# A transformer layer on one core: weight loads and stores placed behind the first quad's strips, FFN results normed from PSUM

### What does this kernel compute?

```python
def _L0_attn_ref(x, W_DQ, W_UQ, W_DKV, W_UK, W_UV, W_O, b_O):
    c_q = jnp.einsum('bnc,qc->bnq', x, W_DQ)
    q = jnp.einsum('bnq,dq->bnd', c_q, W_UQ)
    c_kv = jnp.einsum('bnc,kc->bnk', x, W_DKV)
    k = jnp.einsum('bnk,dk->bnd', c_kv, W_UK)
    v = jnp.einsum('bnk,dk->bnd', c_kv, W_UV)
...
    scores = jnp.einsum('bhqd,bhkd->bhqk', q, k) / SCALE
    causal = jnp.tril(jnp.ones((Nc, Nc), dtype=bool))
    scores = jnp.where(causal, scores, -jnp.inf)
    attn = jax.nn.softmax(scores, axis=-1)
    ctx = jnp.einsum('bhqk,bhkd->bhqd', attn, v)
    ctx = ctx.transpose(0, 2, 1, 3).reshape(Bc, Nc, D_OUT)
    return jnp.einsum('bnd,cd->bnc', ctx, W_O) + b_O
...
    x = fwht(x * SU_ug) / SCALE
    x_up = x @ W_up.T * (Wscale_ug[:INTER] * SCALE)
    x_gate = x @ W_gate.T * (Wscale_ug[INTER:] * SCALE)
    x = jax.nn.silu(x_gate) * x_up
    x = fwht(x * SU_dp) / SCALE
    x = x @ W_down.T * (Wscale_dp * SCALE)
...
    x = x + _layernorm(_L0_attn_ref(_layernorm(x, axis=-1), ...), axis=-1)
    x = x + _layernorm(_L0_ffn_ref(_layernorm(x, axis=-1), ...), axis=-1)
```

### What was edited?

Three things change. In the plan, four groups of loads and the first half's second block of features go behind the issue of given loads of the first keys ("k first", whose parts are quad groups), no longer behind their landing: w_down, which was loaded at the start, and the stores of the second block with the second load of queries go behind the first quad's keys; w_gate, the two vectors (Wscale_dp and b_O) and w_o go behind the last group's keys. The copy of an FFN result out of PSUM is gone: its sums and its norm read PSUM, and the norm gives the bank back. The planner's windows, slacks and caps have other values, and in the plan the operation that makes a middle part also waits for the low part two before it.

```diff
--- before.py
+++ after.py
@@ -48,36 +48,36 @@
 
 PERIOD = 205000.0
 WINDOWS = {
-    "project": [(-0.463, -0.354), (-0.309, -0.260)],
-    "values": [(-0.031, 0.257), (0.031, 0.081)],
-    "maxima": [(-0.407, 0.783), (-0.407, 0.783)],
-    "scores": [(0.004, 0.274), (0.400, 1.000)],
-    "context": [(0.173, 0.576), (0.677, 1.250)],
-    "ffn": [(0.402, 0.939), (1.052, 1.430)],
+    "project": [(-0.463, -0.354), (-0.385, -0.336)],
+    "values": [(-0.100, 0.188), (-0.122, -0.052)],
+    "maxima": [(-0.336, 0.783), (-0.336, 0.783)],
+    "scores": [(0.004, 0.290), (0.402, 1.002)],
+    "context": [(0.173, 0.576), (0.675, 1.230)],
+    "ffn": [(0.397, 0.941), (1.078, 1.468)],
 }
-SLACK = {"PE": 22.0, "ACT": 256.0, "DVE": 33.0, "Pool": 410.0, "SP": 922.0, "FFN": 60000.0}
+SLACK = {"PE": 11.0, "ACT": 164.0, "DVE": 106.0, "Pool": 512.0, "SP": 922.0, "FFN": 96000.0}
 TAIL = {"PE": 205.0, "ACT": 140.0, "DVE": 125.0, "Pool": 95.0, "SP": 100.0}
 SWITCH = 95.0
 TILES = {"pv": "128x32", "ckv": "128x64", "k": "64x128", "v": "64x128"}
-CAPS = {"sa": 2, "st": 2, "gu": 5}
+CAPS = {"sa": 2, "st": 2, "gu": 4}
 BUFFERED = ("sa", "st", "gu")
 FOLD_FROM, FOLD_STEP = -0.40, 0.02
 FIRST_LOADS = (-0.80, -0.30)
 AT_ENDS = {
...
 }
 
...
@@ -250,7 +250,7 @@
 
     kind, rest = op[0], op[1:]
     name = {"xt copy": "xt", "ckv copy": "ckv", "v copy": "v", "row": "sa", "max rest": "mt", "exp": "st",
-            "wo add": "wo", "x2t copy": "x2t", "dn copy": "dn",
+            "wo add": "wo", "x2t copy": "x2t", "out norm": "dn",
             "wq copy": "wq", "wug scale": "wug", "wd scale": "wd"}.get(kind)
     if name:
         return (name,) + rest
@@ -269,10 +269,10 @@
     if kind == "mix":
         stage, _ = rest
         return [("mix", stage - 1, sign) for sign in range(2)] if stage else [("d load",), ("signs",)]
-    if kind in ("ident load", "uq load", "kv load", "h load", "mask load", "w load", "d load"):
+    if kind in ("ident load", "uq load", "kv load", "h load", "mask load", "w load", "g load", "d load", "s load", "o load"):
         return []
-    if kind in ("g load", "s load", "o load", "wq", "ln1 sums", "signs", "minus", "wq copy", "wug", "wd", "wd scale", "wd fold"):
-        return {"g load": [("k first", 0, 0, 0)], "s load": [("k first", 0, 0, 1)], "o load": [("k first", 0, 0, 2)], "wq": [("uq load",)],
+    if kind in ("wq", "ln1 sums", "signs", "minus", "wq copy", "wug", "wd", "wd scale", "wd fold"):
+        return {"wq": [("uq load",)],
                 "ln1 sums": [("x load",) + rest], "signs": [("h load",)] + [("low", 0, 0, which, dt) for which in range(2) for dt in range(DT)],
                 "minus": [("h load",), ("ckv copy", 0, 0)], "wq copy": [("wq",)],
                 "wug": [("g load" if rest and rest[0] > 1 else "w load",), ("minus",), ("q", 0, 0, 1)],
@@ -396,18 +396,25 @@
         return [("gate",) + rest, ("gu",) + rest + (GU_PARTS - 1,)] + ([] if first else [("dn",) + before + (TC // 2 - 1, DN_PARTS - 1)])
     if kind == "dn":
         return [("up", b, a, JT - 1)] + ([("wd fold", FOLDS[1] - 1)] if first else [])
-    if kind == "dn copy":
-        other = [("add", b, a, rest[2] - 1)] if rest[2] else [] if first else [("add",) + before + (TC // 2 - 1,)]
-        return [("dn",) + rest + (DN_PARTS - 1,)] + other
     if kind == "dn sums":
-        return [("dn copy",) + rest]
+        return [("dn",) + rest + (DN_PARTS - 1,)]
     if kind == "lnf root":
         return [("dn sums",) + rest]
     if kind == "out norm":
-        return [("lnf root",) + rest]
+        other = [("add", b, a, rest[2] - 1)] if rest[2] else [] if first else [("add",) + before + (TC // 2 - 1,)]
+        return [("lnf root",) + rest] + other
     if kind == "add":
         return [("out norm",) + rest]
     raise KeyError(kind)
+
+
+def issued_behind(op):
+
+    if op[0] in ("g load", "d load", "s load", "o load"):
+        return [("k first", 0, 0, 0 if op[0] == "d load" else 2)]
+    if op[0] == "store" and op[1:3] == (0, 0) and op[4] or op == ("q load", 0, 0, 1):
+        return [("k first", 0, 0, 0)]
+    return []
 
 
 def probs_turn(op):
...
@@ -511,10 +518,17 @@
             for other in follows(op):
                 left[op] += 1
                 next_ones[other].append((op, True))
+            for other in issued_behind(op):
+                left[op] += 1
+                next_ones[other].append((op, False))
         for order in self.orders.values():
             for one, other in zip(order, order[1:]):
                 left[other] += 1
                 next_ones[one].append((other, False))
+        mids = self.orders["DVE", "mid"]
+        for one, other in zip(mids, mids[2:]):
+            left[other] += 1
+            next_ones[("low",) + one[1:]].append((other, True))
         ready = dict.fromkeys(self.due, 0.0)
         waiting = {engine: set() for engine in TAIL}
         for op in self.due:
...
@@ -937,7 +950,7 @@
                     root("lnf", slice(TC * a + 2 * p, TC * a + 2 * p + 2), 4 * n)
                 if kind == "add":
                     b, a, p = rest_
-                    pool.wait_ge(ffn_ready, turn[("out norm",) + rest_] + 1)
+                    wait_taken(pool, "dn", b, a, p)
                     tiles = xr[:, a, 2 * p:2 * p + 2, :].rearrange("p t d -> p (t d)")
                     nc.gpsimd.tensor_tensor(tiles, tiles, ffn_raw[:].rearrange("p t d -> p (t d)"), ALU.add)\
                       .then_inc(out_ready, 1)
@@ -1042,19 +1055,15 @@
                         wait_taken(act, "gu", b2, a2, (jt - 2) % JT, 1)
                     nc.scalar.activation(tanh_g[:, jt % 2], psum[place(*step)[0]][:], ACT.Tanh, scale=scales_ug[:, JT + jt:JT + jt + 1])\
                       .then_inc(tanh_ready, 1)
-                if kind == "dn copy":
+                if kind == "out norm":
                     b, a, p = rest_
                     wait_past(act, out_ready, n)
-                    nc.scalar.activation(ffn_raw[:].rearrange("p t d -> p (t d)"), src[:], ACT.Copy)\
-                      .then_inc(psum_taken[bank], 1)
-                if kind == "out norm":
-                    b, a, p = rest_
                     act.wait_ge(rooted["lnf"], 4 * (turn[("lnf root",) + rest_] + 1))
                     for i in range(2):
                         at = slice(TC * a + 2 * p + i, TC * a + 2 * p + i + 1)
-                        last = nc.scalar.activation(ffn_raw[:, i], ffn_raw[:, i], ACT.Identity,
+                        last = nc.scalar.activation(ffn_raw[:, i], src[:, D * i:D * (i + 1)], ACT.Identity,
                                                     bias=shift["lnf"][:, at], scale=rstd["lnf"][:, at])
-                    last.then_inc(ffn_ready, 1)
+                    last.then_inc(psum_taken[bank], 1)
 
         @block.vector
         def _(dve):
@@ -1220,9 +1229,9 @@
                       .then_inc(psum_taken[bank], 1)
                 if kind == "dn sums":
                     b, a, p = rest_
-                    wait_taken(dve, "dn", b, a, p)
+                    wait_filled(dve, "dn", b, a, p)
                     for i in range(2):
-                        last = moments("lnf", TC * a + 2 * p + i, ffn_raw[:, i])
+                        last = moments("lnf", TC * a + 2 * p + i, psum[place("dn", b, a, p)[0]][:, D * i:D * (i + 1)])
                     done = step_done(last)
                     dve.wait_ge(dve_done, done)
                     for i in range(2):
```

More of the change, by code:

```diff
@@ L66 @@
 AT_ENDS = {
[L67 to L74, removed]
+    ("context", 0, 0): (0.362, 0.709), ("ffn", 0, 0): (0.321, 1.202), ("project", 0, 0): (-0.225, -0.197),
+    ("scores", 0, 0): (0.419, 0.485), ("values", 0, 0): (0.577, 0.612), ("context", 0, 1): (0.466, 0.937),
+    ("ffn", 0, 1): (1.015, 1.488), ("project", 0, 1): (-0.638, -0.439), ("scores", 0, 1): (0.398, 0.999),
+    ("values", 0, 1): (0.318, 0.395), ("project", 1, 0): (-0.768, -0.459), ("project", 1, 1): (-0.451, -0.194),
+    ("context", 3, 0): (0.055, 0.254), ("ffn", 3, 0): (0.468, 1.466), ("project", 3, 0): (-0.801, -0.451),
+    ("scores", 3, 0): (0.041, 0.304), ("values", 3, 0): (0.097, 0.233), ("context", 3, 1): (0.562, 0.917),
+    ("ffn", 3, 1): (0.709, 1.250), ("project", 3, 1): (-0.564, -0.532), ("scores", 3, 1): (0.364, 0.948),
+    ("values", 3, 1): (0.253, 0.389),
 }
@@ L79 @@
     "wo": "PE", "x2t": "PE", "gu": "PE", "dn": "PE", "wq": "PE", "wug": "PE", "wd": "PE",
-    "xt copy": "ACT", "hi": "ACT", "ckv copy": "ACT", "v copy": "ACT", "exp": "ACT", "x2": "ACT", "x2t copy": "ACT", "tanh": "ACT", "dn copy": "ACT", "out norm": "ACT",
+    "xt copy": "ACT", "hi": "ACT", "ckv copy": "ACT", "v copy": "ACT", "exp": "ACT", "x2": "ACT", "x2t copy": "ACT", "tanh": "ACT", "out norm": "ACT",
     "wq copy": "ACT", "max hi": "ACT", "max cast": "ACT", "wug scale": "ACT", "wd scale": "ACT", "minus": "ACT",
@@ L213, in took @@
         "xt copy": 495, "hi": 495, "ckv copy": 280, "v copy": 495, "x2": 984,
```

(7 more changed lines are left out.)

### What did one profiled run look like?

How to read it: one execution, slowest core, us unless ns; L and a number is a source line. 1 busy time by engine, 2 the same in 40 slices (tenths; PEclk the granted TensorE clock), 3 DMA queues, 4 the chain that set the end, 5 groups by cost and what they waited for, 6 DMA issues and landing times.

```text
span 923.4 us, 13756 instructions
## 1 busy us (share of the span) xinstructions
PE 892.0 (97%) x4856; PEld 451.7 (49%) x4856; DVE 646.8 (70%) x1488; ACT 466.8 (51%) x923; POOL 231.1 (25%) x379
## 2 busy tenths in 40 slices
PE   5999999999999999999999999999999999999996
PEld 3444444445554654446544474445544465334745
DVE  4469997688867767687798685667887666662431
ACT  2345655564555165555664427564664537656221
POOL 3634332101332132232242122210231122111302
PEclk9999999999999999999999999999999999999998
DMA  8995214011210002672134101340220001000000
GB/s 239 326 277 182 59 52 138 18 35 55 63 35 1 1 25 73 196 232 77 33 101 149 35 13 35 105 136 2 65 86 2 2 1 47 1 2 1 12 11 23
DMA packets 72698, 68.05 MB, mean 74 GB/s; under 512 B 9011, under 2 KB 72115, under 8 KB 72627
## 3 DMA queue, kind: packets, MB, share of 16 engines
q1 hardware_dynamic: 72086, 66.65, 23.4%
q10 hardware_dynamic: 544, 0.52, 0.2%
HBM read 37.40 MB, written 29.36 MB: 72 GB/s over the span
## 4 chain that ended last, share of the span: by engine, by line
PE 89%; DVE 4%; ACT 2%; issue 2%; DMA 1%; SPq 1%; POOL 1%; POOLq 0%; DVEq 0%; ACTq 0%
PE psum_X L1413 24%; PE psum_V L1380 14%; PE psum_X L1330 13%; PE psum_X L1360 12%; PE psum_X L1427 12%; PE psum_X L1393 3%; PE psum_X L1285 3%; DVE row_max L1097 2%; PE psum_X L1336 2%; PE psum_X L1253 2%; ACT probs L1021 1%; DMA wug<-w_up_t 1%; PE psum_X L1301 1%; PE psum_X L1263 1%; PE psum_X L1288 1%
## 5 line engine op out<-in xcount | busy, mean ns | idle before, releaser
L1021 ACT ACTIVATE probs<-psum_X 128x512 f32<-128x512 f32 (+1 forms) x608 | 315.7, 576 | 207.7 <-PE psum_X L1360 197.8
L1413 PE MATMUL psum_X<-late,wug 128*128 128x512 f32 x512 | 249.4, 597 | 2.1 <-ACT late L1035 1.2
L1330 PE MATMUL psum_X<-k_stack,q_stack 96*128 96x512 bf16 (+3 forms) x768 | 208.4, 327 | 2.2 <-ACT probs L1021 1.2
L1360 PE MATMUL psum_X<-q_stack,k_stack 99*128 99x512 bf16 (+3 forms) x768 | 202.5, 326 | 1.6 <-ACT probs L1021 0.8
L1097 DVE TENSOR_REDUCE row_max<-psum_X 128x1 f32<-128x512 f32 (+3 forms) x224 | 137.6, 661 | 31.7 <-PE psum_X L1336 28.0
L927 POOL TENSOR_SCALAR_AFFINE_SELECT probs<-probs 128x512 f32<-128x512 f32 x128 | 83.2, 654 | 278.8 <-ACT probs L1021 278.6
L1100 DVE TENSOR_REDUCE row_max<-psum_X 128x1 f32<-128x512 f32 x192 | 125.4, 681 | 36.9 <-PE psum_X L1330 36.4
L1380 PE MATMUL psum_V<-probs,v_ones 128*32 128x512 f32 (+3 forms) x1536 | 143.8, 492 | 2.4 <-POOL probs L927 1.1
L1103 DVE CUSTOM_DVE_ANT_0 psum_X<-psum_X,mask 128x384 f32<-128x384 f32 (+1 forms) x192 | 116.0, 645 | 31.9 <-PE psum_X L1330 31.0
L1413 PEld LDWEIGHTS psum_X<-late,wug 128*128 128x128 f32 x512 | 92.6, 190 | 71.2 <-issue 54.3
L1427 PE MATMUL psum_X<-wd,hT 128*128 128x256 f32 x512 | 126.2, 380 | 0.9 <-DVE hT L1219 0.9
(11 more groups left out here) (92 smaller groups left out, 668.5 us busy)
## 6 DMA issues: line engine op xcount, KB each, us to landing
k_stack<-k_scratch SPq DMA_DIRECT2D x30, 384.0 KB, 4.4
q_stack<-q_scratch SPq DMA_DIRECT2D x24, 384.0 KB, 4.7
q_scratch<-parts SPq DMA_DIRECT2D x16, 384.0 KB, 3.1
k_scratch<-parts SPq DMA_DIRECT2D x16, 384.0 KB, 3.0
xr<-x SPq DMA_DIRECT2D x8, 512.0 KB, 3.8
q_scratch<-parts SPq DMA_DIRECT2D x16, 256.0 KB, 3.1
k_scratch<-parts SPq DMA_DIRECT2D x16, 256.0 KB, 3.2
out<-xr SPq DMA_DIRECT2D x16, 256.0 KB, 2.1
```

Source lines behind the costliest of these rows:

```text
L1021: nc.scalar.activation(probs[:, slot, h:h + heads, columns], scores, ACT.Exp, scale=DH ** -0.5)\
L1330: last = nc.tensor.matmul(dst[:, keys * i:keys * (i + 1)], q_stack[0:KS, a, head + i, P * qt - CH * a:P * (qt + 1) - CH * a], k_stack[0:KS ...
L1360: last = nc.tensor.matmul(dst[:, width * i:width * (i + 1)], k_stack[0:KM, head + i, P * kt:P * (kt + 1)], q_stack[0:KM, a, head + i, colu ...
L1413: last = nc.tensor.matmul(psum[bank][:], wug[:, c, j0:j0 + P], x2T[:, c, :], start=(c == 0), stop=(c == DT - 1))
```

### How long did it take before?

| what | value |
|---|---|
| time, median of 3 runs (range) | 924.81 us (924.74 to 925.3) |
| the profiled execution: time, span | 925.15 us, 923.4 us |
| granted TensorE clock | 0.997 |
| TensorE busy | 892.0 us, 97% of the span |
| VectorE busy | 646.8 us, 70% |
| ScalarE busy | 466.8 us, 51% |
| GpSimd busy | 231.1 us, 25% |
| DMA moved | 68.05 MB, mean 74 GB/s |

### Did it help?

Run time stayed within half a per cent, up by 0.43%.

The changed kernel is slower: 930.32 us in the median of 11 runs (926.78 to 933.74) against 925.47 us before (11 runs, 924.74 to 926.95), a ratio of 1.0043 with a 95% interval of 1.0027 to 1.0058. The profiled execution took 933.74 us with a span of 932.0 us; it is the slowest of the eleven, so its rows show more of the loss than the median has.

The account below looks back on a forecast made before the run. TensorE was taken to bound the kernel, busy 892 of 923.4 us, so gains come from its idle time. Sum: 924.8 - 2.4 (w_up wait) - 0.6 (last copy) = 921.8 us, between 917.5 and 925.8.

Parts of the forecast that it names:

- w_up lands earlier: 2.4 us: At the front, the first fold of the FFN weights no longer waits for the load of w_up: 2.4 us gained.
- The copy leaves the end: 0.6 us: At the end, the last FFN product's copy out of PSUM (0.61 us) leaves the chain before its sums: 0.6 us gained.
- The longer hold of a bank costs nothing: A PSUM bank held through sums, root and norm, about 3.5 us instead of 0.6, with few TensorE waits: zero.
- The new order moves some us either way, put at zero: Between the two ends, the new windows reorder everything; this may move by some us either way, put at zero.
- The strongest way to the other side: the folds come later, TensorE waits for VectorE, 926 us: During VectorE's row maxima, w_gate and w_down folds come later and TensorE waits: some 4 us net, 926 us.

### Why was the prediction wrong?

The forecast was 921.8 us, 3.0 us faster; the kernel took 930.32 us, 4.85 us slower in the medians. The two gains that the forecast added up (2.4 and 0.6 us) came; the effects that it put at zero cost more than both. About half of the 4.85 us is traced to its cause; without that cause the kernel takes 927.80 us, still above the forecast's range of 917.5 to 925.8 us, and the rest stays open.

**The main cause.** The load of w_down was moved behind the first quad's strips. It landed at 31 us, and GpSimd's additions that mix w_down moved with it, from 24.6-34 us, where VectorE had been idle for 12.8 us, to 31-41 us, onto VectorE's norm of the second sequence, which the new order had put there. The norm's four operations took 7.53 us in place of 1.4, and TensorE waited 4.9 us for the row maxima behind them. With GpSimd held back until the norm was done, and nothing else altered, the norm took 1.38 us, that wait was gone, and the kernel took 927.8 us: 2.5 of the 4.85 us. In an execution where the collision is seen it costs more: 5.8 us between the profiled spans (932.0, the slowest of the changed kernel's runs, and 926.2). With products added that kept TensorE at work in the waits, so that the clock stayed at 1.00 through that of 4.9 us, the kernel with the blocked norm was 5.9 us slower than the one without it (932.06 against 926.16 us on one chip).

GpSimd's additions held the norm's operations up: of VectorE's four, the three that started after GpSimd's first addition took 7.20 us together, one addition of 2.4 us each, where one takes 0.41 us alone. GpSimd lost little (two additions in 4.74 and 4.69 us, 4.66 before). The row maxima taken beside the last addition kept their pace (four in 2.34 us). The Trainium skill's page "SBUF — State Buffer", section "Who interferes with whom", has this: VectorE shares one pair of SBUF ports with GpSimd, a tensor_scalar in a 2-port mode needs that pair, whoever starts first keeps it for the whole instruction, and a tensor_reduce never contends. By that rule the norm waits for whole additions, if its operations run in such a mode; the trace agrees (6.1 us lost to additions of 2.4 us), and the undisturbed maxima agree as well.

**"w_up lands earlier: 2.4 us."** Right. The wait for w_up is gone, and TensorE idled 8.2 us in the first 30 us in place of 10.4. Where the collision is taken away, the first product with the values starts at 78.41 us, 1.4 us before the kernel before has it (79.78); with the collision it starts at 84.39 us.

**"The copy leaves the end: 0.6 us."** Right: 3.91 us from the last products to the issue of the last addition, where it was 4.52. Sums and norm read PSUM in 0.76 and 1.02 us, about what they had taken from SBUF (0.75 and 1.09 us).

**"The longer hold of a bank costs nothing."** Right of this kernel as a whole, wrong as a rule. TensorE's idle time between 200 and 880 us is 5.0 us, and was 4.9. But with the old windows the norm out of PSUM alone took 934.75 us, 9.0 us more than the kernel before: the planner makes another order of it, with 3.8 us more idle time in that stretch. Only 0.4 us of waits ended on the norm itself, so the hold would act through the order, which was not shown apart.

**"The new order moves some us either way, put at zero."** This is the step that failed: of the late w_down only the gain was counted, and what hangs on it in the new order was put at nothing. It cost 2.5 us in the medians and 4 to 6 us where the collision is seen, and with the part that is still open it used up both gains. The profile before showed VectorE busy for 1.80 us and GpSimd for 8.80 between 20 and 30 us, the time in which the mixing lay, and that the mixing hangs on the load of w_down stood in the program. The question of where the moved load's follower would run, and beside what, was not asked.

**"The strongest way to the other side: the folds come later, TensorE waits for VectorE, 926 us."** Right in whom TensorE waits for, wrong in why: VectorE was late because GpSimd held it up, not because the folds no longer filled TensorE's time.

**What stays open.** With GpSimd held back the kernel is still 2.0 us slower than the kernel before run beside it (925.76 us; a ratio of 1.0018, 1.0009 to 1.0028), though TensorE's idle time is 2.2 us less in all. TensorE's busy time is 5.0 us longer, and the stretch from 100 to 125 us runs at a clock of 0.73 on average. Added products that kept the clock up there for most of the time came with about 1 us (between two marks in the traces, 80.24 and 79.22 us), which is not clear of noise: the same traces differ by 1.1 us the other way ahead of these marks, and the ratios to the kernel before, 1.0018 and 1.0007, have intervals that overlap. Half the maxima of two quads won 1.6 us; taking the last of these maxima before other work won nothing (928.61 us). Where the rest lies was not found: the new windows were never tried alone, and the delayed additions now hold up a cast of VectorE (1.97 us in place of 0.43).

Nor is it known why the changed kernel's runs spread over 7 us. They fall in two groups: six of 930.3 us and more with a mean clock of 0.989 to 0.990, and five of 928.8 us and less with 0.991 to 0.994, near the ten runs with GpSimd held back (927.39 to 928.51 us, 0.990 to 0.994). A collision that happens in some runs and not in others would do it, but only a run with it was profiled, so this is not shown.

### What carries over to other kernels?

When a load moves, follow it to its consumer on another engine, and look in the rows of before at what runs beside the consumer's new place, on VectorE above all where the consumer is GpSimd. A planner that knows each engine's durations but not that two engines block each other can put such work side by side, as it did here. A list order planned anew is another kernel: undoing one part of a change together with a new plan (934.75 and 932.79 us here) prices the new order, while a wait added to a fixed order tests the cause (927.80 us here).

### What did the hardware show unexpectedly?

The granted clock fell to 0.50, the lower of TensorE's two levels (1.2 of 2.4 GHz), in a wait of 4.9 us of TensorE, and in the kernel with GpSimd held back in a wait of 2.5 us, where it stayed from about 107 to 120 us. The same wait of 2.5 us, 6.0 us later in the changed kernel, left the clock at 1.00; there it fell in the next wait, of 1.8 us, which ended at 119.7 us.

With products added in these waits the time at 0.50 went from some 13.5 us to some 3.5 us (an estimate from the mean clocks 0.73 and 0.93 over 25 us), and about 1.0 us came back between two marks in the traces, not 5. VectorE was busy for 7.95 of the 8 us from 106 to 114 us in the slow stretch, so it may have set the pace there; this was not shown. The Trainium skill's page "TensorE: Matmul & The Clock Gate", section "Terms", puts the penalty at about the throttled time times the share of the clock that is lost; here the traces have far less, and the measurement decides.
